# Softmax factors on GpSimd, and another order of maxima and lows on VectorE

## The edit

The two instructions of `row_recip` leave VectorE. GpSimd computes the same factors ahead of its highs: the row sum to the power of -1, then times 2^14. On VectorE the third maximum of a turn comes ahead of the first low, and in its place at the head of the turn stands a wait for the lows of the unit before.

```diff
+            def factors(u, p):
+
+                c = slice(p * QT, p * QT + QT)
+                pool.wait_ge(exp_done, u * QT + QT)
+                pool.tensor_tensor(recip[:, c], denom[:, c], minus_one[:, :], ALU.pow).then_inc(recip_done, 1)
+                pool.wait_ge(recip_done, u + 1)
+                pool.tensor_scalar(scaled[:, c], recip[:, c], S_P, 1.0, ALU.mult, ALU.mult).then_inc(scaled_ready, 1)
+                pool.wait_ge(scaled_ready, u + 1)
+
             def high(u, t, p):
 
-                if t == 0:
-                    pool.wait_ge(scaled_ready, u + 1)
                 if u > 1:
...
             def turn(u, p):
+                factors(u, p)
                 for t in HI_POOL:
                     high(u, t, p)
...
-            def row_recip(u, p):
-
-                c = slice(p * QT, p * QT + QT)
-                dve.wait_ge(exp_done, u * QT + QT)
-                dve.reciprocal(recip[:, c], denom[:, c]).then_inc(recip_done, 1)
-                dve.wait_ge(recip_done, u + 1)
-                dve.tensor_scalar(scaled[:, c], recip[:, c], S_P, None, ALU.mult).then_inc(scaled_ready, 1)
-
...
-                row_recip(u + 1, q)
+                if ahead:
+                    dve.wait_ge(lo_done, u * QT + QT)
                 maximum(0)
                 maximum(1)
+                maximum(2)
                 low(u + 1, 0, q)
                 between(0)
-                maximum(2)
                 low(u + 1, 1, q)
                 between(1)
                 maximum(3)
...
-            row_recip(0, 0)
             for t in range(QT):
                 row_maximum(1, t, 1, t % 2)
                 low(0, t, 0)
```

## What the kernel has to compute

```python
q = ln @ Wq + bq                                   # ln: layernormed tokens, 512 per sequence
kv = concatenate([xn, ln]) @ Wkv + bkv             # 77 + 512 = 589 keys
sim = einsum('bhid,bhjd->bhij', q * DH ** -0.5, k) # 8 heads of 128
attn = softmax(sim, axis=-1)
out = einsum('bhij,bhjd->bhid', attn, v) @ Wo + bo
x = x + tanh(g_xattn) * out
x = x + tanh(g_ffn) * ffn(layernorm(x))            # top 2 of 8 experts, and a shared branch
```

## The kernel as it stood

| | |
|---|---|
| time, median of 3 runs | 248.83 us (248.19 to 249.76) |
| profiled execution: its own time, its span | 249.82 us, 248.0 us |
| busy share of the span: PE, DVE, ACT, POOL | 93%, 87%, 66%, 38% |
| share of the chain that ended last: DVE, PE, issue, ACT, POOL | 42%, 28%, 17%, 5%, 2% |
| idle time of POOL before its highs, for `scaled` of line 672 | 103.6 us over 48 highs |

### Its profile

One profiled execution on the slowest core, in us unless ns is written; L12 is line 12 of the kernel. 1 busy time (PEld: TensorE's weight loads), 2 busy tenths in 40 slices (PEclk: granted clock), 3 DMA queues, 4 the chain that ended last, 5 costly groups with the idle time before them and its releaser, 6 DMA issues.

```text
span 248.0 us, 6602 instructions
## 1 busy us (share of the span) xinstructions
PE 231.4 (93%) x2212; PEld 154.0 (62%) x2212; DVE 216.5 (87%) x504; ACT 162.7 (66%) x305; POOL 93.5 (38%) x120
## 2 busy tenths in 40 slices
PE   7799999789999999999989899879999999999992
PEld 3758344357776677677757577647766656666562
DVE  2687899988999999999999988983889998878786
ACT  2578799558777778877847676654675656565651
POOL 7400000321444323444419533098664931131310
PEclk9799999979999999999999999999999999999999
DMA  6980000085566766657685649554000000100001
GB/s 219 433 357 3 1 1 0 0 143 114 133 147 146 169 137 141 146 127 145 157 144 125 142 102 170 130 121 92 4 0 3 0 0 0 45 0 0 0 1 42
DMA packets 71546, 23.81 MB, mean 96 GB/s; under 512 B 67758, under 2 KB 71015, under 8 KB 71399
## 3 DMA queue, kind: packets, MB, share of 16 engines
q1 hardware_dynamic: 71328, 23.47, 39.3%
q10 hardware_dynamic: 199, 0.09, 0.1%
HBM read 6.26 MB, written 0.52 MB: 27 GB/s over the span
## 4 chain that ended last, share of the span: by engine, by line
DVE 42%; PE 28%; issue 17%; ACT 5%; POOL 2%; DVEq 2%; DMA 1%; ACTq 0%; POOLq 0%
DVE halves L678 14%; DVE w_att L663 9%; DVE x_tok L844 5%; DVE v_lo L821 4%; ACT g_hi L533 4%; PE ps_s L907 3%; PE ps_s L909 3%; PE ps_s L908 3%; PE ps_o L907 2%; PE ps_o L909 2%; PE ps_o L908 2%; PE ps_t L907 2%; PE ps_t L909 2%; PE ps_t L908 2%; POOL halves L297 2%
## 5 line engine op out<-in xcount | busy, mean ns | idle before, releaser
L297 POOL TENSOR_SCALAR halves<-w_att,scaled 128x640 f16<-128x640 f32 x48 | 44.8, 950 | 103.6 <-DVE scaled L672 103.6
L442 ACT ACTIVATE w_att<-w_att,shift 128x589 f32<-128x589 f32 (+1 forms) x64 | 49.9, 781 | 32.2 <-DVE w_att L663 32.1
L678 DVE SCALAR_TENSOR_TENSOR halves<-w_att,scaled,halves 128x640 f16<-128x640 f32 x64 | 58.0, 926 | 1.2 <-POOL halves L297 1.2
L663 DVE TENSOR_SCALAR_CACHE_REDUCE w_att<-ps_s 128x589 f32<-128x589 f32 (+1 forms) x64 | 48.3, 765 | 3.7 <-PE ps_s L909 3.7
L907 PE MATMUL ps_o<-pt,v_hi 128*128 128x128 f16 x256 | 48.0, 222 | 2.6 <-DMA pt<-halves 2.6
L908 PE MATMUL ps_o<-pt,v_hi 128*128 128x128 f16 x256 | 47.7, 221 | 0.0
L909 PE MATMUL ps_o<-pt,v_lo 128*128 128x128 f16 x256 | 47.7, 221 | 0.0
L907 PE MATMUL ps_s<-kv_hi,g_hi 128*128 (+2 forms) x128 | 37.3, 292 | 2.8 <-DVE w_att L663 2.8
L908 PE MATMUL ps_s<-kv_lo,g_hi 128*128 (+2 forms) x128 | 37.3, 291 | 0.0
L528 ACT ACTIVATE v_hi<-ps_s 128x512 f32<-128x512 f32 x36 | 21.5, 597 | 22.0 <-PE ps_s L909 21.9
L909 PE MATMUL ps_s<-kv_hi,g_lo 128*128 (+2 forms) x128 | 31.5, 292 | 0.0
(11 more groups left out here) (168 smaller groups left out, 492.4 us busy)
## 6 DMA issues: line engine op xcount, KB each, us to landing
w_s<-in_w_ffn SPq DMA_DIRECT2D x1, 3456.0 KB, 14.9
pt<-halves SPq DMA_TRANSPOSE x64, 2.8
x_tok<-in_x SPq DMA_DIRECT2D x2, 256.0 KB, 4.1
w_att<-in_wk_t SPq DMA_DIRECT2D x1, 512.0 KB, 4.5
w_att<-in_wq_t SPq DMA_DIRECT2D x1, 512.0 KB, 5.8
w_att<-in_wv_t SPq DMA_DIRECT2D x1, 512.0 KB, 6.5
pt<-in_L_xattn_Wo SPq DMA_DIRECT2D x1, 512.0 KB, 7.4
out<-x_tok SPq DMA_DIRECT2D x1, 256.0 KB, 2.4
```

The source lines that it names most:

```text
L297: pool.tensor_scalar(halves[:, p, t, :, 0, :], probs[:, p, t, :, :], scaled[:, p * QT + t:p * QT + t + 1], 1.0, ALU.mult, ALU.mult).then_i ...
L442: act.activation(e, e, ACT.Exp, scale=-1.0, bias=shift[:, c], accum_out=denom[:, c]).then_inc(exp_done, 1)
L663: dve.tensor_scalar(w_att[:, bass.ds((p * QT + t) * PADDED, KEYS)], ps_s[bank][:, 0:KEYS], -EXP_SCALE, None, ALU.mult, ALU.min, accum_out= ...
L678: dve.scalar_tensor_tensor(halves[:, p, t, :, 1, :], probs[:, p, t, :, :], scaled[:, p * QT + t:p * QT + t + 1], halves[:, p, t, :, 0, :], ...
```

## Timing with the edit

Slower: a run takes 6.4% more time than it did.

The changed kernel takes 265.81 us (median of 4 runs, 263.77 to 266.35), the kernel before 248.69 us in the runs beside it: a ratio of 1.064 (95% interval 1.059 to 1.069). It is slower by 17 us, 2.4 times what was forecast, and outside the range. The profiled execution took 263.77 us and has a span of 262.0 us. All medians in this text are over all runs of a kernel, but one run of the kernel before (254.4 us), one with only the order changed (272.5 us) and one of the changed kernel written out (266.6 us) were slow at a lower granted clock and are left out of the ratios.

The account below looks back on a forecast made before the run. The prediction took a loop from the last low through context transposes, tile 2's scores and third maximum as the bound: 248.8 + 7 (loop) + 1 (DMA) - 1 (last turn) = 256 us. It predicted 255.8 us, range 251.5 to 260.

Parts of the forecast that it names:

- VectorE sets the pace before, and hardly idles: Attention stage of the kernel before: VectorE repeats a turn every 7.27 us and hardly idles.
- 0.28 us a turn leave VectorE, about 4 us if nothing else moved: Head of each VectorE turn: two small instructions go, saving 0.28 us, over 15 turns about 4 us.
- the 245 us that the prediction held against itself: Rival: TensorE runs ahead enough with tile 2's scores, the 0.28 us saving stands; about 245 us; faster by over 1%: 0.08.
- GpSimd's power of 1.29 us is mostly hidden: GpSimd's power, 1.29 us, starts when the last exponential ends, during VectorE's maxima, so it is mostly hidden.
- The third maximum would wait for its scores, 0.8 us: VectorE reaches the third maximum at 114.93, before tile 2's scores are ready, and idles about 0.8 us.
- The loop is last low, context transposes, scores of tile 2, third maximum, lows: 7.78 us: VectorE-TensorE loop: 2.96 us from last low to scores plus 4.82 us of lows with third maximum; 7.78 against 7.27.
- another 0.1 us a turn: First low nearer to the last: its transposing DMA may hold TensorE another 0.1 us a turn.
- The sum: Whole kernel: 248.8 + 7 + 1 - 1 = 256 us, the 7 being 0.5 us in each of fourteen turns.
- The last turn gets its factors sooner, about 1 us: Last turn, without maxima: its factors come sooner, giving about 1 us back.

## Afterwards

### Why the prediction came out at less than half of the loss

The main cause of the loss is the new place of the third maximum, ahead of the first low. The order alone, with the factors left on VectorE, took 269.1 us against 249.7 for the kernel before beside it; the old order with the factors on GpSimd took 251.6. The first low of a unit feeds a transposing DMA, for which TensorE's product of query tile 0 waits; the context transposes and the scores that the next third maximum needs come behind that product. With the maximum in front, these waits close into a loop of 8.60 us, and a turn (the distance from one unit's context transposes to the next) before took 7.27. When TensorE was given constants for that product, so that it did not wait for the DMA, the changed kernel fell from 265.8 to 254.6 us.

- **VectorE sets the pace before, and hardly idles: right, but TensorE was just as full.** VectorE's maxima waited 3.7 us for scores in the whole kernel before; in the changed one 24.5 us. In one of the first eight turns before, which are a loop in the program (98.65 to 105.89 us), TensorE was idle for 0.02 us and VectorE for 0.03.
- **0.28 us a turn leave VectorE, about 4 us if nothing else moved: right in size, worth nothing in the first turns.** With and without the two small instructions the new order has turns of 8.60 and 8.59 us. With only the factors moved no looped turn got shorter than 7.27 us either, as the time turned into a wait of 0.24 us for scores, and the last eight distances stayed (63.8 us against 63.7). So the 245 us that the prediction held against itself were not to be had by taking these instructions away.
- **GpSimd's power of 1.29 us is mostly hidden: right for this order.** It took 1.41 us on average, and no low waited for it. Under the old order it is not hidden: that kernel was 2 us slower than the one before (ratio 1.0087), with a first low that waited 0.35 us and took 1.41 us in some turns.
- **The third maximum would wait for its scores, 0.8 us: right.** It waits 0.65 us in each such turn. The second one waits too, up to 0.97 us, which was not foreseen: its scores also come behind the context transposes.
- **The loop is last low, context transposes, scores of tile 2, third maximum, lows: 7.78 us. This is the step that failed.** The loop is real and 7.57 us long, as the run without the DMA wait showed, but it isn't the one that binds. The one that binds leaves by the first low, not the last: third maximum and first low 1.60 us, DMA 2.73, start of TensorE 0.04, product of tile 0 0.68, context transposes and scores up to the next third maximum 2.83, in all 7.88 us in the turns that are written out in the program. The prediction read the transposes at 112.92 us as waiting for the last low, which had ended at 112.76; they stood behind the product for tile 0, which ran from 112.25 on. It took the DMA as a term beside the loop, "another 0.1 us a turn"; it is worth 0.3 us there (7.88 against 7.57). The page of before had what was needed for it, 2.8 us from issue to landing:

```profile
pt<-halves SPq DMA_TRANSPOSE x64, 2.8
```

- **Nothing was put down for the start of TensorE behind a wait, and for the longer product.** In the eight turns that are a loop with computed addresses, the product starts 0.38 us after the data has landed and takes 1.08 us instead of 0.68. Written out, these turns fell from 8.60 to 7.88 us and the kernel from 265.8 to 261.8 us. Both numbers stood in the trace of before: the tile landed at 104.45 us, the product started at 104.81 and the context transposes at 105.89. The rows of the prediction are from the first written-out turn, where the product takes 0.67 us (112.25 to 112.92).
- **The sum.** 0.5 us for each of 14 turns plus 1 us for the DMA were forecast, 8 us. Measured, seven distances grew by 1.28 us each on average (60.2 us against 51.2), and the last eight by 0.8 us each (70.5 against 63.7). Two of the last eight are 9.86 and 10.01 us long, because the DMA of tile 0, now a link of the loop, landed late, 4.25 and 4.36 us after its issue. The chain of the second one:

```profile
160.05 4.36 DMA pt<-halves
```

- **The last turn gets its factors sooner, about 1 us: right in size.** The last distance is 9.28 us against 10.20; with only the factors moved it is 9.48, but with only the order changed it is 9.86, so not all of the 0.9 us is shown to come from the factors.

The Trainium skill, page "DMA: Bandwidth & Descriptors", section "Anatomy of one DMA — SWDGE (gpsimd) path", gives a DMA a fixed cost of about 2.0 us besides the moving of its bytes, and puts most of it into the receipt after the last byte. That page describes DMAs issued by GpSimd; these are issued by SyncE. The size comes near in this trace, 1.6 us: in the changed kernel data of the transposed tile moved for about 1.1 of the 2.7 us. The split does not agree: the first low ended at about 108.8 us, the data moved from about 110.0 to 111.1, and the landing was at 111.56, so 1.2 us came before the data and 0.4 us behind it. The measurement decides: here most of the wait stands ahead of the first byte. The throughput of the DMA engines from 106 to 114 us, in 40 slices of 0.2 us:

```profile
GB/s 291 289 102 0 0 0 0 0 0 0 0 0 0 0 0 0 0 0 0 0 151 288 291 294 258 30 3 198 288 291 288 230 14 23 246 289 287 297 166 4
```

What remains open: it was not tested whether the gaps of TensorE in the looped turns are the computing of its addresses or another part of what a loop adds; the run wrote out both together. Of the 6.7 us that the last eight distances grew by, only the two late DMAs were traced; the rest was not taken apart.

### What to carry to other kernels

When instructions change places on one engine of a pipeline, write down every loop of waits through the other engines that passes the moved instruction, by rows, each with its DMA latency as a full term (here 2.7 us), and take the longest. Read the terms from the kind of turn that repeats most, looped or written out. A loop that was covered before by other work on the busy engine appears only when its first link moves. Moving a wait for another engine's result ahead of work that feeds a DMA delays that DMA by the wait and by the moved work: here one maximum of 0.7 us in front of one low cost up to 1.3 us a turn. A freed instruction is worth its time only where its engine is still the one that binds and no other is as full: here 0.28 us less on VectorE became 0.24 us of waiting for TensorE.

### What the runs showed of the hardware

TensorE behind a DMA wait is slower to get going in a turn with computed addresses. In the changed kernel's looped turns the weight loads of tile 0's product have gaps (PEld timeline). When TensorE multiplied constants in that product and did not wait for the DMA, in turns that are looped as well, the same twelve matmuls follow each other every 0.055 us.

```profile
111.94 0.10 PEld L907 LDWEIGHTS ps_o<-pt,v_hi 128*128 x1 [1.35 <-issue]
111.95 0.10 PEld L908 LDWEIGHTS ps_o<-pt,v_hi 128*128 x1
112.03 0.10 PEld L909 LDWEIGHTS ps_o<-pt,v_lo 128*128 x1
112.18 0.10 PEld L907 LDWEIGHTS ps_o<-pt,v_hi 128*128 x1
```

Each new set of operands comes 0.24 us after the last (111.94, 112.18), where 0.17 us is the pace in the written-out turn. The looped turns of the kernel before have the same gaps (1.08 us for the product), although TensorE shows no idle time ahead of it: the tile landed at 104.45 us, TensorE worked on scores, and the product started at 104.81, 0.36 us after the landing (0.38 in the changed kernel). The wait was there, behind other work. The engine apparently prepares these operands ahead when nothing holds it, and cannot while it waits; that is a reading of the gaps, not a test.

Writing out TensorE's loop made the kernel before 3 us slower (251.7 against 248.3 us). Its program is fetched in 15 instruction packets (0.25 MB) instead of 11 (0.18 MB), and its turns vary from 6.8 to 8.4 us. From 62 to 66 us of that kernel (throughput in slices of 0.1 us, then the queue of instructions):

```profile
GB/s 41 192 269 274 274 205 41 0 164 0 0 0 0 0 0 0 0 3 8 8 8 10 10 10 8 84 279 289 287 284 152 225 230 248 289 287 287 287 269 228
...
q8 instruction: 1, 0.02, 1.5%
```

```profile
65.72 0.23 PE L907 MATMUL ps_o<-pt,v_hi 128*128 128x128 f16 x1 [1.13 <-DMA pt<-halves]
```

A transposing DMA whose last low had ended at 60.3 us held TensorE until 65.72. Its data started to move near 62.1, stopped near 62.9 and went on at 64.5, and in the gap a trickle of 8 to 10 GB/s ran, with one instruction packet in the window. In the changed kernel written out, a tile was as late at 92.5 us with such a packet in its window. Over all seven traces 71 of the 448 transposing DMAs landed more than 3.3 us after their issue, where the usual is 2.8. Every one of the 71 had an instruction packet under way between issue and landing; of the 377 others 59 had. So the late ones go together with instruction fetches; no run isolated whether the fetch is the cause, nor that the extra packets are what makes the written-out kernel slower.
